# Second performer stage: stride planes in place of gathered patches, 64-row taps, statistics in batches of four units

## The chip, the cores and the metric

One Trainium2 chip, one core. The time is the device time of one execution in microseconds (us), compared as the median of several runs. All data is 32-bit float.

## The reference, cut to what matters

The kernel is a small vision network on 64 images of 3 x 84 x 84: an unfold (7x7, stride 4) and a first performer, an unfold (3x3, stride 2) and a second performer, an unfold and a projection, then two attention layers. The change is in the second unfold and second performer. There each image is a map of 64 channels on 21 x 21 points; each of the 121 tokens is a 3x3 patch at stride 2, so 576 features:

```python
t = _unfold(t, 3, 2, 1)               # (64, 121, 576)
h = _ln(x, n1g, n1b)                  # mean and variance over the 576 features
kqv = h @ kqvw + kqvb
kp, qp = (_prm_exp(k, wrand), _prm_exp(q, wrand))
D = jnp.einsum('btm,bm->bt', qp, jnp.sum(kp, 1))[..., None]
kptv = jnp.einsum('btd,btm->bdm', v, kp)
y = jnp.einsum('btm,bdm->btd', qp, kptv) / (D + 1e-08)
y = v + (y @ projw + projb)
h2 = _ln(y, n2g, n2b)
return y + (jax.nn.gelu(h2 @ w1 + b1, approximate=False) @ w2 + b2)
```

`_prm_exp(x, w)` is exp(x·w − |x|²/2)/√32, with 32 random features.

## The kernel before, in words

The program has five stages one after the other on the same engines: the first performer (`pe_one`, `act_one`, `dve_one`, `pool_one`), its MLP (`pe_mlp(pe, one)` and so on), the second performer (`pe_performer`, `act_performer`, `dve_performer`, `pool_performer`), its MLP, and the tail with the attentions. Each engine runs a list of instructions written by hand; semaphores (`k[...]`, `x_made[...]`) tie the lists together. Nothing is scheduled by a planner.

The layer norm is folded into the weights: the product of raw patches and `wcat` (column-centred, with the random features folded in) goes to PSUM with the mean as one more column (`MEAN`), and only the multiplication with 1/std and the bias are left to VectorE (`z`).

The second performer works in 16 units of four images. The maps of the first performer, padded to 23 x 23, stand in `y1_all` (in `late`): partitions 0 to 63 hold the channels of one image, 64 to 127 those of the next, so a unit is two pairs. Per unit, before:

- `gather_x`: ScalarE (`act_gather`, L661) makes the patches of the two images in the lower partitions, VectorE (`dve_gather`, L606) those in the upper ones, with 9 copies of 64 x 242 each, into `xbuf`. `TAPS` puts two of the nine taps above one another (rows 0 to 63 and 64 to 127), the ninth alone, so there are five slabs, 2420 columns in all.
- ScalarE squares all of it (`act_patches`, L673); VectorE adds the five slabs (`dve_taps`, L1144) into `tapsum`.
- TensorE, `pe_main`: for each of the four images five matmuls with 258 columns (L1514; four with 128 rows, one with 64), and one with a single column for the mean of squares (L1516).
- VectorE, for each half unit: mean and variance in four small operations (`dve_var`, L1115 to L1123), then GpSimd's power for 1/std (`pool_rstd`, L431), then `z` from PSUM (`dve_z`, L1134).
- ScalarE squares k and q (L631), VectorE sums them (`xd`, L1154) and adds (`arg`, L1162), ScalarE exponentiates (L640). TensorE: kv sums and the transposed q (`pe_kvq`, L1631, L1633); ScalarE copies both (L649, L650); TensorE `mp` (L1640), ScalarE copies it (L657); TensorE `y` (L1648); VectorE divides (`dve_back`, L1174 to L1179), GpSimd adds the residual (L441, L449) into `y_mem`. SyncE waits for the last `y` before it loads the weights of the tail.

These lists are two periods long and run in a hardware loop, with first and last units peeled (`periods`).

The first performer, which is not changed, already does several things that the new second one does: statistics through four matmuls with 32 columns (`pe_streams1`, L1527) in batches of four pairs, one power per batch (`pool_rstd1`, L485), and matmuls of 64 rows for two images in alternation (`pe_main1`, L1555; those with 128 rows are L1559). Its kv, q, mp and y matmuls are L1570, L1575, L1585 and L1598; it is written out in full, without a loop.

## Time and profile before

| | |
|---|---|
| median of 3 runs | 1297.43 us (1296.57 to 1304.65) |
| the profiled execution's own time | 1295.99 us |
| its span, first to last instruction | 1294.1 us |
| second performer, from the last output of the MLP before to the first sums of the MLP behind | 487.2 to 731.2 us of the span |
| mean granted TensorE clock | 0.936 |

Times in the rows count from the span's start. The profile gives for each engine its busy time, and for each idle time what ended it. A matmul of 32-bit floats stands in the trace as two records (LDWEIGHTS on PEld with MATMUL on PE, twice), a transpose as one. A record's duration contains the pipeline's delay, so the pace of matmuls is read from the starts, not from the durations.

### The profile page before, as it was taken

What the parts mean: (1) busy time and instruction counts of PE and PEld (TensorE: products, weight loads), DVE (VectorE), ACT (ScalarE), POOL (GpSimd) and SP (SyncE); (2) the same over time, 40 slices, a digit from 0 to 9 for tenths busy, and PEclk for the clock granted to TensorE, in tenths of its full rate; (3) what the DMA queues carried; (4) which work ended last, traced back from release to release, by engine and by line L of the source; (5) the groups of instructions that cost most, each with busy time, mean ns of one, the idle gap of its engine ahead of it and who ended that gap; (6) DMA issues with size and microseconds to landing.
All of it is one profiled execution on the core that took longest, in us unless ns stands there. A gap on an engine that the chain in (4) does not pass through costs nothing.

```text
span 1294.1 us, 24170 instructions
## 1 busy us (share of the span) xinstructions
PE 1096.5 (85%) x7632; PEld 853.3 (66%) x7632; DVE 926.5 (72%) x4060; ACT 644.0 (50%) x1605; POOL 456.1 (35%) x411
## 2 busy tenths in 40 slices
PE   2699999999885995899999656799989898989975
PEld 1467777776663663666666335688878888888864
DVE  2266666766666975788888523779999898989972
ACT  0235444445334884565655335446655565556421
POOL 1113444324426761121122421234534444454422
PEclk9999999999886996999999686789999999999987
DMA  5322222220000000000000010000000000000000
GB/s 149 98 69 72 67 79 68 69 66 2 1 1 1 1 1 1 1 1 0 0 0 1 31 46 1 1 4 3 5 5 3 5 3 5 3 5 3 7 7 6
DMA packets 20853, 28.69 MB, mean 22 GB/s; under 512 B 3759, under 2 KB 20208, under 8 KB 20786
## 3 DMA queue, kind: packets, MB, share of 16 engines
q1 hardware_dynamic: 19114, 25.07, 6.7%
q10 hardware_dynamic: 1672, 2.77, 0.8%
q8 instruction: 37, 0.61, 0.2%
q14 instruction: 30, 0.25, 0.1%
HBM read 26.01 MB, written 1.82 MB: 22 GB/s over the span
## 4 chain that ended last, share of the span: by engine, by line
PE 30%; DVE 28%; issue 21%; POOL 8%; ACT 6%; SPq 3%; DMA 2%; ACTq 2%; POOLq 0%; DVEq 0%
DVE work L1033 6%; PE psum L1559 5%; DVE late L1383 4%; PE psum L1555 4%; PE psum L1790 3%; POOL late L563 3%; DVE work L1144 2%; DVE late L1371 2%; DVE late L1303 2%; PE psum L1678 2%; PE psum L1692 2%; DMA late<-in_x 2%; ACT late L661 2%; SPq L413 2%; PE psum L1585 2%
## 5 line engine op out<-in xcount | busy, mean ns | idle before, releaser
L1514 PE MATMUL psum<-a_wcat,work 128*121 128x258 f32 (+1 forms) x640 | 170.6, 404 | 30.4 <-DVE work L1144 30.4
L563 POOL TENSOR_TENSOR late<-late,kmask 96x648 f32<-96x648 f32 x88 | 117.3, 1344 | 156.4 <-ACT late L862 156.1
L1033 DVE SCALAR_TENSOR_TENSOR work<-psum,rstd,work 126x256 f32<-126x256 f32 x256 | 108.8, 479 | 81.1 <-PE psum L1559 81.1
L1514 PEld LDWEIGHTS psum<-a_wcat,work 128*121 128x121 f32 (+1 forms) x640 | 112.1, 189 | 70.6 <-issue 35.7
L1559 PE MATMUL psum<-work,late 128*126 128x256 f32 x512 | 130.7, 399 | 0.0
L692 ACT ACTIVATE work<-work 126x512 f32<-126x512 f32 x64 | 40.6, 634 | 156.0 <-DVE work L1033 156.0
L1559 PEld LDWEIGHTS psum<-work,late 128*126 128x126 f32 x512 | 93.4, 192 | 34.1 <-issue 22.6
L1790 PE MATMUL psum<-late 96*108 96x216 f32 x528 | 105.0, 348 | 0.0
L1790 PEld LDWEIGHTS psum<-late 96*108 96x108 f32 x528 | 90.9, 175 | 4.9
L469 POOL TENSOR_TENSOR y_mem<-work 126x512 f32<-126x512 f32 x32 | 40.6, 1270 | 149.5 <-DVE work L1066 149.5
L431 POOL TENSOR_TENSOR rstd<-var_eps,neg_half 121x2 f32<-121x2 f32 x32 | 22.6, 706 | 186.3 <-DVE var_eps L1123 186.3
L1383 DVE MATCH_REPLACE8 late<-late 108x36 f32<-108x36 f32 x528 | 87.8, 180 | 0.0
L506 POOL TENSOR_TENSOR rstd_m<-var_eps_m,neg_half 126x8 f32<-126x8 f32 (+1 forms) x40 | 74.6, 1866 | 28.4 <-DVE var_eps_m L1232 28.1
L1371 DVE MAX8 late<-late 108x8 f32<-108x36 f32 x792 | 83.3, 181 | 1.0
L1144 DVE TENSOR_REDUCE work<-work 128x484 f32<-128x2420 f32 x16 | 72.5, 4533 | 2.3 <-ACT work L673 2.3
L1555 PE MATMUL psum<-work,late 64*126 64x256 f32 x512 | 73.2, 406 | 0.5 <-DVE a_b1c L999 0.5
L661 ACT ACTIVATE late<-y_mem 64x108 f32 (+1 forms) x198 | 61.8, 312 | 17.3 <-DVE qscale L1278 14.5
L661 ACT ACTIVATE work<-late 64x242 f32 (+1 forms) x144 | 63.4, 440 | 13.2 <-PE psum L1516 10.8
L556 POOL TENSOR_TENSOR late<-late,neg_half 108x1 f32<-108x1 f32 x44 | 23.9, 543 | 128.1 <-DVE late L1295 128.0
L1758 PE MATMUL psum<-late,work 97*96 97x108 f32 x352 | 67.3, 274 | 1.3 <-ACT late L852 0.9
L1723 PE MATMUL psum<-y_mem,late 128*108 128x192 f32 (+1 forms) x220 | 49.0, 345 | 21.2 <-ACT late L661 21.2
L1759 PE MATMUL psum<-late,work 96*96 96x108 f32 x352 | 65.3, 268 | 0.0
(219 smaller groups left out, 2679.6 us busy)
## 6 DMA issues: line engine op xcount, KB each, us to landing
late<-in_x SPq DMA_DIRECT2D x28, 346.5 KB
late<-in_x SPq DMA_DIRECT2D x28, 220.5 KB
late<-in_x SPq DMA_DIRECT2D x28, 110.2 KB
out<-late SPq DMA_DIRECT2D x22, 81.0 KB
late<-in_x ACTq DMA_DIRECT2D x4, 346.5 KB
late<-in_x ACTq DMA_DIRECT2D x4, 220.5 KB
work<-in_wqkv SPq DMA_DIRECT2D x2, 436.5 KB
y_mem<-in_a_w SPq DMA_DIRECT2D x1, 480.0 KB
```

The costliest lines, as they stand in the source:

```text
L506: nc.gpsimd.tensor_tensor(rstd_m[par][0:st.nt, :], var_eps_m[par][0:st.nt, :], neg_half[0:st.nt, :], ALU.pow).then_inc(m["rstd"], 1)
L563: nc.gpsimd.tensor_tensor(fr.kx[:, half, :].rearrange("p (i h t) -> p i h t", i=GI, h=6), keys.broadcast_to([HALF, GI, 6, T3]), kept.broad ...
L661: return nc.scalar.activation(dst, src, ACT.Copy)
L1033: last = nc.vector.scalar_tensor_tensor(out=z1[p % 2][0:NT1, 2 * c + i, 0:NW], in0=psum[0:NT1, 2 * i + h, at:at + NW], scalar=rstd1[b % 2] ...
L1144: nc.vector.tensor_reduce(tapsum[par][:, 0:NCH * T2].rearrange("p (c t) -> p c t", c=NCH), xsqbuf.rearrange("p (c k t) -> p c t k", c=NCH, ...
L1371: last = nc.vector.max(out=top[i][:, hd, :], in_=src[:, hd, :])
L1383: last = nc.vector.match_replace(out=found_in[i + 1][:, hd, :], in_to_replace=top[i][:, hd, :], in_values=src[:, hd, :], imm_value=-HUGE)
L1514: last = nc.tensor.matmul(psum[0:st.nt, c, 0:columns], patches(st, xbuf[par], c, kk), st.wcat_all[0:rows, kk, 0:columns], start=(kk == 0), ...
L1555: nc.tensor.matmul(dst(i, c), x[rows, 2, NT1 * c:NT1 * c + NT1], wb[rows, :], start=(c % 2 == 0), stop=False, skip_group_check=True)
L1559: last = nc.tensor.matmul(dst(i, c), x[:, i, NT1 * c:NT1 * c + NT1], wa[:, :], start=False, stop=True, skip_group_check=True)
L1758: nc.tensor.matmul(dst, w_qkv[:, 0, cols], fr.hnT[:, 0, :], start=True, stop=False)
L1790: last = nc.tensor.matmul(psum[0:GT, fr.narrow, 216 * half:216 * half + 216], fr.qx[:, half, GT * i:GT * i + GT], fr.kx[:, half, 216 * i:2 ...
```

## The change

The patches are not gathered any more. For each column offset kw the map is copied into a plane: even map rows (12 x 11 points, used by kh = 0 and 2) by VectorE, odd ones (11 x 11, for kh = 1) by ScalarE, with all 128 partitions and both pairs in one copy, so three copies per engine and unit. Each of the nine taps is a contiguous piece of 121 columns of a plane (`plane_at`). A tap has 64 rows, so the main product has nine matmuls per image, and those of the pair's two images alternate between rows 0 to 63 and 64 to 127 and between two PSUM banks. As each image needs the weights of every tap on its own rows, a second copy of `wcat` with the halves exchanged (`swapped`) is made by two DMAs on SyncE's queue. Mean and mean of squares come from the maps: ScalarE squares the two maps of a unit (128 x 1058), four matmuls of 32 columns add over channels with `hot` for one unit of four, ScalarE copies the sums of four units, VectorE adds the 3 x 3 windows in four operations, one transpose brings the tokens onto the partitions; variance and power follow once for 16 images. q is kept in two halves of 64 rows, so `y` is two matmuls of 64 rows with 130 columns. The semaphores count on from the first performer's values instead of being advanced by SyncE. All is written out in full, without a loop. Buffers in `work` are laid out anew; the tail's `wqkv` and `wproj` go to other places in it.

```diff
-            sp.wait_ge(k["y"], two.k0 + two.units)
+            sp.wait_ge(w["mlp_set"], 2)
+            for lower, taps in ((0, NTAP - 1), (EMB, NTAP)):
+                sp.dma_start(swapped[lower:lower + EMB, 0:taps, :],
+                             two.wcat_all[EMB - lower:P - lower, 0:taps, 0:MEAN]).then_inc(x_made["swapped"], 16)
+            sp.wait_ge(*k2("y", UNITS2))
...
+        def pool_rstd2(pool, b):
+            pool.wait_ge(*k2("var_eps", b + 1))
...
+            nc.gpsimd.tensor_tensor(rstd2[b % 2][0:T2, :, :], var_eps2[0:T2, :, :],
+                                    half1[0:T2, 0:16].rearrange("p (a i) -> p a i", a=2), ALU.pow).then_inc(k["rstd"], 1)
...
+        def plane_at(kh, kw):
+            return kw * EVEN + kh // 2 * S2 if kh % 2 == 0 else 3 * EVEN + kw * ODD
+
+        def make_planes(eng, copy, u, kh, rows):
+
+            if u >= 2:
+                eng.wait_ge(*k2("main", 2 * (u - 1)))
+            maps = y1_all[:, 2 * u:2 * u + 2, :].rearrange("p n (r c) -> p n r c", c=PAD1)
+            for kw in range(3):
+                at = plane_at(kh, kw)
+                last = copy(planes[u % 2][:, :, at:at + rows * S2].rearrange("p n (r c) -> p n r c", c=S2),
+                            maps[:, :, kh:kh + 2 * rows - 1:2, kw:kw + 2 * S2 - 1:2])
+            last.then_inc(k["taps"] if kh else x_made["even"], 1)
...
+            nc.gpsimd.memset(summap, 0.0)
+            nc.gpsimd.memset(mp, 0.0).then_inc(x_made["set"], 1)
             nc.gpsimd.memset(y2_all, 0.0).then_inc(zeroed, 1)
...
+        def act_square2(act, u):
+            if u >= 2:
+                act.wait_ge(*k2("streams", u - 1))
+            nc.scalar.activation(msq[u % 2], y1_all[:, 2 * u:2 * u + 2, :], ACT.Square).then_inc(k["xsq"], 1)
...
+        def act_two(act):
+            act.wait_ge(x_made["set"], 2)
+            make_planes(act, act_copy, 0, 1, S2)
+            act_square2(act, 0)
+            for u in range(-AHEAD2, UNITS2 + 1):
+                if 0 <= u - 1:
+                    act_squares2(act, u - 1)
+                if u + AHEAD2 + 1 < UNITS2:
+                    act_square2(act, u + AHEAD2 + 1)
+                if 0 <= u - 1:
+                    act_exp2(act, u - 1)
+                if 0 < u + 1 < UNITS2:
+                    make_planes(act, act_copy, u + 1, 1, S2)
+                if 0 <= u - 1:
+                    act_copies2(act, u - 1)
+                    act_mp2(act, u - 1)
+                if u + AHEAD2 < UNITS2 and (u + AHEAD2) % 4 == 3:
+                    act_sums2(act, (u + AHEAD2) // 4)
...
+        def dve_two(dve):
+            make_planes(dve, nc.vector.tensor_copy, 0, 0, S2 + 1)
+            for u in range(-1, UNITS2 + 2):
+                if 0 <= u - 1 < UNITS2:
+                    dve_xd2(dve, u - 1)
+                    dve_arg2(dve, u - 1)
+                if 0 < u + 1 < UNITS2:
+                    make_planes(dve, nc.vector.tensor_copy, u + 1, 0, S2 + 1)
+                if (u + 1) % 4 == 0 and u + 1 < UNITS2:
+                    dve_window(dve, (u + 1) // 4)
+                if 0 <= u < UNITS2:
+                    dve_z2(dve, u, 0)
+                if 0 <= u - 2:
+                    dve_back2(dve, u - 2)
+                if (u + 1) % 4 == 0 and u + 1 < UNITS2:
+                    dve_var2(dve, (u + 1) // 4)
+                if 0 <= u < UNITS2:
+                    dve_z2(dve, u, 1)
...
+        def pe_streams2(pe, u):
+
+            i, b = u % 4, u // 4
+            pe.wait_ge(*k2("xsq", u + 1))
...
+            for g in range(4):
+                src = y1_all[:, 2 * u + g % 2, :] if g >= 2 else msq[u % 2][:, g % 2, :]
+                last = nc.tensor.matmul(psum[32 * g:32 * g + 32, 7, 0:T1], hot[:, 32 * i:32 * i + 32],
+                                        src.rearrange("p (r c) -> p r c", c=PAD1)[:, 1:1 + S1, 1:1 + S1],
+                                        start=(i == 0), stop=(i == 3), skip_group_check=True)
...
+            taps = [(kk, upper, tap) for kk, pair in enumerate(TAPS) for upper, tap in enumerate(pair)]
+            for n, (kk, upper, tap) in enumerate(taps):
+                at = plane_at(*tap)
+                for i in range(2):
+                    rows = slice(EMB * i, EMB * i + EMB)
+                    weights = two.wcat_all if i == upper else swapped
+                    last = nc.tensor.matmul(psum[0:T2, 2 * h + i, 0:MEAN], planes[u % 2][rows, h, at:at + T2],
+                                            weights[rows, kk, 0:MEAN], start=(n == 0), stop=(n == len(taps) - 1),
+                                            skip_group_check=True)
...
+        def pe_two(pe):
+            pe.wait_ge(x_made["swapped"], 32)
+            for u in range(-AHEAD2, UNITS2 + 2):
+                if u == -1:
+                    pe_main2(pe, 0, 0)
+                if 0 < u < UNITS2:
+                    pe_main2(pe, u, 0)
+                if 0 <= u - 2:
+                    pe_y2(pe, u - 2)
+                if (u + 1) % 4 == 0 and 0 <= u + 1 < UNITS2:
+                    pe_select2(pe, (u + 1) // 4)
+                if 0 <= u < UNITS2:
+                    pe_main2(pe, u, 1)
+                if 0 <= u - 1 < UNITS2:
+                    pe_kvq2(pe, u - 1)
+                if u + AHEAD2 < UNITS2:
+                    pe_streams2(pe, u + AHEAD2)
+                if 0 <= u - 1 < UNITS2:
+                    pe_mp2(pe, u - 1)
```

TensorE's list in the middle of the second performer, before: one period of the loop but its last chunk (L1514 and L1516 are `pe_main`, L1631 and L1633 `pe_kvq`, L1640 `pe_mp`, L1648 `pe_y`).

```order
510 L1514 MATMUL psum<-a_wcat,work 121x258 x5
511 L1516 MATMUL psum<-a_inv,work 121x1
512 L1627 REGISTER_ALU
513 L1631 MATMUL psum<-work 65x32 x4
514 L1633 MATMUL psum<-ident,work 128x121
515 L1510 REGISTER_ALU
516 L1514 MATMUL psum<-a_wcat,work 121x258 x5
517 L1516 MATMUL psum<-a_inv,work 121x1
518 L1640 MATMUL psum<-a_paug,work 128x65
```

The same engine in the same place now, from the end of one half unit's main product over what stands between it and the next (L1625 is `pe_main2`, L1636 and L1638 `pe_kvq2`, L1601 `pe_streams2`, L1644 `pe_mp2`; ten rows of L1625 as these make a half unit of 18 matmuls).

```order
653 L1625 MATMUL psum<-swapped,work 121x257 x2
654 L1625 MATMUL psum<-a_wcat,work 121x257 x2
655 L1625 MATMUL psum<-swapped,work 121x257
656 L1636 MATMUL psum<-work 65x32 x4
657 L1638 MATMUL psum<-ident,work 128x121
658 L1601 MATMUL psum<-work,hot 32x441 x2
659 L1601 MATMUL psum<-late,hot 32x441 x2
660 L1644 MATMUL psum<-a_paug,work 128x65
661 L1625 MATMUL psum<-a_wcat,work 121x257
```

The single-column matmul behind every chunk is gone, and the kv, q and mp matmuls, which stood between chunks, now stand together once per unit with the four sums of a later unit among them.

VectorE's list before, from one half unit's `z` to the next (L1144 is `dve_taps`, L1162 `arg`).

```order
499 L1154 TENSOR_REDUCE xd<-work 121x8
500 L1134 SCALAR_TENSOR_TENSOR work<-psum,rstd,a_bias 121x257 x2
501 L1141 REGISTER_ALU
502 L1144 TENSOR_REDUCE work<-work 128x484
503 L1162 SCALAR_TENSOR_TENSOR work<-xd,work 121x256
504 L1114 REGISTER_ALU
505 L1115 COPY stat<-psum 121x4
```

VectorE's list now, one whole unit without statistics (L1156 `xd`, L1163 `arg`, L461 `make_planes`, L1147 `z`, L1173 to L1179 `dve_back2`).

```order
446 L1156 TENSOR_REDUCE xd<-work 121x8
447 L1163 SCALAR_TENSOR_TENSOR work<-xd,work 121x256
448 L461 COPY work<-late 128x2x132 x3
449 L1147 SCALAR_TENSOR_TENSOR work<-psum,rstd_1,a_bias 121x257 x2
450 L1173 TENSOR_SCALAR den<-psum 121x4
451 L1175 RECIPROCAL rec<-den 121x4
452 L1179 TENSOR_TENSOR work<-psum,rec 121x256
453 L1147 SCALAR_TENSOR_TENSOR work<-psum,rstd_1,a_bias 121x257 x2
```

The sum over the slabs between `z` and `arg` is gone, and so are the nine patch copies; three plane copies stand ahead of the first `z`.

## Rows read from the trace of the kernel before

**Rows 1.** Windows: stretch, length, busy PE, PEld, DVE, ACT, POOL, clock, DMA.
```profile
567.00:594.00 27.00, 25.11 (x124) 17.63 (x123) 23.36 (x55) 16.84 (x37) 5.56 (x9) 1.00 0.00 0
```
**Rows 2.** Timeline of VectorE over one unit: start, length, instruction, idle before.
```profile
661.65 0.88 DVE L1134 SCALAR_TENSOR_TENSOR work<-psum,rstd,a_bias 121x257 f32<-121x257 f32 x2 [0.30 <-POOL rstd L431]
662.45 4.53 DVE L1144 TENSOR_REDUCE work<-work 128x484 f32<-128x2420 f32 x1
...
669.80 2.66 DVE L606 COPY work<-late 64x242 f32 x9
673.39 0.16 DVE L1115 COPY stat<-psum 121x4 f32<-121x4 f32 x1 [0.93 <-PE psum L1516]
...
675.07 0.88 DVE L1134 SCALAR_TENSOR_TENSOR work<-psum,rstd,a_bias 121x257 f32<-121x257 f32 x2 [0.28 <-POOL rstd L431]
```
**Rows 3.** Timeline of all engines, 683 to 694 us (one chunk and the next unit's start).
```profile
683.95 2.54 PE L1514 MATMUL psum<-a_wcat,work 128*121 128x258 f32 x10
...
685.78 0.28 PEld L1514 LDWEIGHTS psum<-a_wcat,work 64*121 64x121 f32 x2 [0.34 <-issue]
686.10 2.21 ACT L673 ACTIVATE work<-work 128x2420 f32<-128x2420 f32 x1
686.41 0.28 PEld L1516 LDWEIGHTS psum<-a_inv,work 128*121 128x121 f32 x2 [0.34 <-issue]
...
686.89 2.58 PE L1514 MATMUL psum<-a_wcat,work 128*121 128x258 f32 x10
...
693.87 0.48 PE L1514 MATMUL psum<-a_wcat,work 128*121 128x258 f32 x1 [0.88 <-DVE work L1144]
```
**Rows 4.** First performer, timeline of TensorE, 300 to 311 us; last row: narrower stretch.
```profile
300.64 0.58 PE L1527 MATMUL psum<-work 96*32 96x462 f32 x2
...
301.86 0.66 PE L1585 MATMUL psum<-a_paug,work 65*128 65x65 f32 x4 [0.24 <-ACT work L712]
302.45 1.13 PE L1555 MATMUL psum<-work,late 64*126 64x256 f32 x8
303.51 1.99 PE L1559 MATMUL psum<-work,late 128*126 128x256 f32 x8
305.44 0.72 PE L1598 MATMUL psum<-work 64*126 64x130 f32 x8
305.99 1.03 PE L1555 MATMUL psum<-work,late 64*126 64x256 f32 x8
306.94 1.99 PE L1559 MATMUL psum<-work,late 128*126 128x256 f32 x8
308.77 1.08 PE L1570 MATMUL psum<-work 126*65 126x32 f32 x16
309.69 0.41 PE L1575 MATMUL psum<-ident,work 126*128 126x126 f32 x2
...
305.99 0.59 PE L1555 MATMUL psum<-work,late 64*126 64x256 f32 x4
```
**Rows 5.** The stage's start, timeline from 487 us, and one window (as rows 1).
```profile
487.22 4.04 ACT L661 ACTIVATE work<-late 64x242 f32<-64x242 f32 x9
...
501.43 4.94 PE L1514 MATMUL psum<-a_wcat,work 128*121 128x258 f32 x10 [14.91 <-DVE work L1144]
...
513.21 0.88 DVE L1134 SCALAR_TENSOR_TENSOR work<-psum,rstd,a_bias 121x257 f32<-121x257 f32 x2 [0.88 <-POOL rstd L431]
...
508.00:511.00 3.00, 3.00 (x8) 1.74 (x7) 0.00 (x0) 0.00 (x0) 0.00 (x0) 0.55 0.00 0
```
**Rows 6.** GpSimd's power: 32 columns (first performer), 8 columns (MLP), timeline.
```profile
214.11 5.44 POOL L485 TENSOR_TENSOR rstd<-var_eps,half 126x32 f32<-126x32 f32 x1 [0.57 <-DVE var_eps L1085]
...
478.16 2.01 POOL L506 TENSOR_TENSOR rstd_m<-var_eps_m,neg_half 126x8 f32<-126x8 f32 x1 [0.33 <-DVE var_eps_m L1232]
```
**Rows 7.** The stage's end, timeline of VectorE.
```profile
721.38 0.88 DVE L1134 SCALAR_TENSOR_TENSOR work<-psum,rstd,a_bias 121x257 f32<-121x257 f32 x2 [0.18 <-POOL rstd L431]
...
731.18 0.69 DVE L1220 TENSOR_REDUCE sum<-y_mem 121x8 f32<-121x512 f32 x1 [0.82 <-POOL y_mem L449]
```

More of the change, by code:

```diff
@@ L608, in gather_ops @@
             return last
-        def gather_x(eng, copy, done, j, par, i):
-            n = nth(j, par)
-            if not peeled(j):
-                eng.wait_ge(k["main"], NCH * (n + (two.k0 - 1)))
-            src = y1_all[:, bass.ds(n * 2, 2), :].rearrange("p n (r c) -> p n r c", c=PAD1)
-            x = xbuf[par].rearrange("p (n i k r c) -> p n i k r c", i=2, k=NTAP, c=S2, n=2)
-            gather_ops(copy, lambda row, kk: x[row:row + EMB, :, i, kk, :, :], src, S2, i).then_inc(done, 1)
         def gather_g(copy, it, i):
```

432 lines of the change are left out of this document (185 added, 247 removed).

## The prediction

> **What bounds the kernel now.** I read the windows first, then VectorE's timeline, then TensorE's. The reader is to see in the windows [rows 1] that two engines are close to full in the middle of the stage: TensorE 25.11 of 27 us, VectorE 23.36, while ScalarE has 16.84 and GpSimd 5.56, at the full granted clock. In VectorE's timeline [rows 2] one unit lasts from 661.65 to 675.07, 13.42 us. Two pieces stand out: the sum over the slabs, 4.53 us, and nine patch copies, 2.66 us. It also waits 0.93 us for TensorE's last chunk. TensorE's timeline [rows 3] shows the other side: it waits 0.88 us for the sum over the slabs at each new unit, and otherwise works, but not well. From one chunk's start (683.95) to the next (686.89) are 2.94 us, of which ten matmul records at full width would need 2.2. The rest is around the changes of shape: PEld stands idle 0.34 us before the 64-row tap and again before the single column. So the stage is a ring of both engines, and the path through it holds nearly all of TensorE's list (12.5 us of 13.42).
>
> **TensorE after the change.** The first performer already runs what is new, so the prices come from there [rows 4]. Matmuls of 64 rows that alternate between halves run side by side: four records last 0.59 us, eight last 1.03, so two more pairs of records cost 0.44, or 0.22 us a pair. The full-width matmuls behind them (306.94 to 308.77, eight records) cost 0.23 each. A pair of 64-row records thus costs what one full-width record does. The new main product of a unit has 9 taps x 4 images = 36 matmuls = 72 records = 36 pairs: 36 x 0.22 = 7.9 us. Per unit I add: `y` with four records, half of L1598's 0.55 (305.44 to 305.99), 0.28; kv with eight records, half of L1570's 0.92 (308.77 to 309.69), 0.46; one transpose, half of 0.41, 0.2; the four sums and the wait for ScalarE's copy behind them, 300.64 to 301.86, 1.22; `mp` with two records, half of 0.59 (301.86 to 302.45), 0.3. Going from 64 rows to full width and back costs something at each crossing: the alternating run of four pairs takes 0.95 to the next start against 0.88 at pace, and the first record behind a change starts its follower 0.1 later; I take 0.3 for both crossings. Sum 10.7. Every fourth unit has one more transpose between 64-row runs, 0.4 at most, 0.1 a unit. Period: 10.8 us, against 13.42.
>
> Row and page differ here in size. The rows show 0.34 us of idle PEld per change of shape in the old list [rows 3], but only some 0.1 to 0.2 us lost per crossing in the first performer's starts [rows 4]. The Trainium skill ("TensorEngine Tiling (Array Packing)", Key Properties) says that changing the tiling mode, not just the tile, drains the engine. By that rule all four changes of a new unit (into kv, into the 32-column sums, into `mp`, back to 64 rows) would cost the 0.34 of rows 3, some 0.7 a unit more than I have and 11 us in all, which would give 1256; the sum above goes by the starts in rows 4.
>
> **The other engines, which must hide.** VectorE has 23.36/27 x 13.42 = 11.6 us a unit. The slab sum (4.53), the copies (2.66) and eight small statistics of 0.16 (1.3) go, leaving 3.1 to 3.7. Three plane copies of 128 x 264 come: from the nearest row, 2.66/9 = 0.30 for 242 columns, 0.32 each, 1.0; if copies over all 128 partitions cost twice that, 2.0. Windows and variance for four units are eight operations between 0.16 and 0.4, some 2.5 us, 0.6 a unit. Together 5 to 6.5 us of 10.8. ScalarE has 8.4 a unit; nine copies (4.04, [rows 5]) and the square (2.21, [rows 3]) go, leaving 2.1; three plane copies (3/9 of 4.04 = 1.35, or 2.7 if twice), a square of 1058 columns (between 1.0 by proportion and 2.21) and a quarter of one 441-column copy come: about 4.8, at most 7. Both are hidden behind TensorE even at the upper ends, as long as the order lets them. Order: `arg` no longer stands behind the slab sum. Behind the end of a unit's second half on TensorE come `z` (0.9), the ScalarE copies of kv, q and `mp` of the unit before, then squares, `xd`, `arg` and exp; that chain ends some 6 us after it. TensorE asks for exp only after kv, sums and `mp` of the unit before and two half products, 3 + 8 = 11 us. Planes are made a unit ahead; the statistics of four units are ready five units ahead. I count nothing for these. GpSimd's power is 2.01 us at 8 columns and 5.44 at 32 [rows 6]; at 16 I take 3.2, once in four units, hidden except in the start.
>
> The DMA work: SyncE's 30 semaphore increments at the change of stage go (it is waited for by nobody there), two copies of `wcat` into `swapped` are issued behind SyncE's last input loads in the first performer and are done some 100 us before they are used. If they were not, the start would show it. The extra fills of GpSimd at the very start end before VectorE's first work, which waits for weights. Zero for both.
>
> **The start of the stage.** Before: ScalarE begins at 487.22, TensorE at 501.43, at half the clock (ten records last 4.94 us instead of 2.54), the clock rises near the end of the window 508 to 511 (mean 0.55), and the first `z` is at 513.21 [rows 5]. Now: two small fills on GpSimd, 488.2; odd planes 1.35 and the first square 1.1 on ScalarE, 490.6. Then four rounds of square and sums; at half the clock a round of sums is twice 0.85 (1.22 less 0.24 of waiting and 0.1 of delay, [rows 4]), so 1.7 a round, 497.4. TensorE goes straight into the first half product; if the clock rises some 9 us after it starts to work, as before, that is near 500, so a third of the product runs at half speed: end 503. Selection, four small operations (0.8), power (3.2): first `z` at 507.6, done 508.5. TensorE meanwhile does sums and the second half. The second unit's product starts at 509.6. From there 14 periods of 10.8 (151.2) lead to the last unit's, and half, `y`, half (8.2) to its end: 669.0.
>
> **The end.** Before, from the last `z` (721.38) to the MLP's first sum (731.18) are 9.8 us [rows 7], a chain of small steps through all engines; the new chain has the same steps. Last `z` at 669.3, MLP at 679.1 instead of 731.18: 52.1 us less. What follows (MLP, the tail's weights loaded when the last `y` is done, the tail) hangs on that moment and shifts with it. The profiled execution took 1295.99, so 1243.9; the median of the runs is 1.4 above it: 1245.3.
>
> **Rivals.**
> (1) TensorE's list is the bound but its round trips show: `mp` waits for ScalarE's copies that stand behind three plane copies, `y` for `yn`, each crossing drains. Against it: ScalarE is idle more than a third of the unit. For it: the first performer, built the same way, does show 0.24 us before `mp` [rows 4], and the page's drain rule adds 0.7. With 1.4 us more a unit, 12.2: 15 x 1.4 = 21 more, 1266. It would still be faster.
> (2) The alternating pairs do not stay side by side over a run of 36 records, but go one after another; then a unit costs 7.9 more, 18.7 instead of 13.42: (18.7 - 10.8) x 15.5 = 122 more than the forecast, 1368, slower. It decides from the point where more than a third of the pairs are serial (10.8 + 2.6 = 13.4). For it: no run in the trace is longer than eight records, and 36 records in 3.9 us come with as many weight loads. Against it: the sixteen records of L1570 start every 0.058 us on average, so issuing is not the limit at 0.11, and nothing in the run of eight slows down [rows 4]. The Trainium skill ("TensorEngine Tiling (Array Packing)", Gotcha 1) says that different row tiles cannot access the same PSUM bank at the same time. Here the two images of a pair go to banks 2h and 2h+1, as they do to different banks in L1555, so that rule would not make them serial.
> (3) The ring stays with VectorE or ScalarE: a plane copy with stride 2 in both dimensions over 128 partitions costs several times what the 64-row copies did, and the period stays at 13.4. Against it: the old copies have the same strides and 242 columns at 0.30 and 0.45 us. Only the start's gain of 5 us would be left: 1292, within 1%.
> (4) The pieces between the runs are shorter than I count, since the copy hides `mp`'s wait and the start's clock rises sooner: period 10.3, 1237.
>
> **How the numbers follow.** Forecast with a period between 10.5 and 11.5: 0.73, time 1245.3. Rival 1: 0.12; rival 4: 0.08; rival 3: 0.03; rival 2: 0.04. The range 1234 to 1267 takes in rivals 1 and 4 and leaves out under 0.2. One per cent is about what a measurement of this kernel can tell, 13 us here: faster by more 0.93 (forecast, 1, 4), within 1% 0.03 (3), slower 0.04 (2).
>
> **What would show it.** Right: TensorE busy above 95% in the middle, its 36-record runs 3.9 to 4.0 us long from first start to the next instruction, a period near 10.8, VectorE and ScalarE under 60%, first `z` near 508, last `y` near 678, every later stage the same length. Wrong: L1625's records in one run starting 0.22 apart each; PE idle before `kvq` for exp or before the first half for planes; a first half at half clock to its end; a tail that grew.

## The result, and the profile after

The changed kernel takes 1234.92 us (median of 4 runs, 1234.12 to 1235.83), the kernel before 1297.0 us (median of 4). The ratio is 0.9509, 95% interval 0.9473 to 0.9545: 62 us less. The profiled execution took 1234.12 us, its span is 1232.3 us. The forecast was 1245.3: direction and mechanism as said, the gain 10 us larger. Two terms were sized too large, what stands between TensorE's products and the time at half clock at the stage's start; smaller misses the other way took a part of it back.

| us of the span | before | forecast | after |
|---|---|---|---|
| stage begins (first work on the maps) | 487.22 | 487.2 | 486.83 |
| second unit's main product starts | | 509.6 | 505.65 |
| last half product ends, last `z` starts | 721.38 | 669.0, 669.3 | 659.80, 659.92 |
| first sum of the MLP behind | 731.18 | 679.1 | 670.95 |
| from there to the end | 562.9 | 562.9 | 561.4 |

The windows of the kernel after, middle of the stage and then its start: stretch, length, busy PE, PEld, DVE, ACT, POOL, granted clock, DMA.

```profile
540.00:567.00 27.00, 27.00 (x259) 21.29 (x261) 11.64 (x35) 10.54 (x30) 3.28 (x5) 1.00 0.01 1
567.00:594.00 27.00, 26.01 (x237) 19.83 (x235) 12.52 (x38) 13.22 (x36) 6.20 (x6) 1.00 0.01 2
...
490.00:493.00 3.00, 3.00 (x20) 0.68 (x17) 2.73 (x2) 1.83 (x3) 2.38 (x1) 0.51 0.00 0
493.00:494.00 1.00, 0.98 (x8) 0.00 (x0) 0.00 (x0) 1.00 (x1) 0.00 (x0) 0.78 0.00 0
494.00:496.00 2.00, 1.92 (x18) 1.09 (x20) 0.33 (x1) 1.99 (x4) 0.00 (x0) 1.00 0.03 8
```

TensorE is busy for all 27 us of the first window, against 25.11 in [rows 1], and VectorE has fallen from 23.36 to 11.64. In the second window 1 us of TensorE is missing, of which more below. At the start the clock is at its lower level (1.2 GHz) from 490.0 to 493.4 only; in [rows 5] it was still there at 508.

TensorE's timeline over one ordinary unit, 547.74 to 557.93: start, length, instruction.

```profile
547.74 0.47 PE L1625 MATMUL psum<-a_wcat,work 64*121 64x257 f32 x1
547.75 0.47 PE L1625 MATMUL psum<-swapped,work 64*121 64x257 f32 x1
548.06 0.38 PE L1625 MATMUL psum<-a_wcat,work 64*121 64x257 f32 x1
...
551.74 0.39 PE L1654 MATMUL psum<-work 64*121 64x130 f32 x4
551.97 0.38 PE L1625 MATMUL psum<-a_wcat,work 64*121 64x257 f32 x1
...
555.96 0.66 PE L1636 MATMUL psum<-work 121*65 121x32 f32 x8
556.46 0.30 PE L1638 MATMUL psum<-ident,work 121*128 121x121 f32 x1
556.69 0.56 PE L1601 MATMUL psum<-work,hot 128*32 128x441 f32 x2
...
557.56 0.44 PE L1644 MATMUL psum<-a_paug,work 65*128 65x65 f32 x2
557.93 0.48 PE L1625 MATMUL psum<-a_wcat,work 64*121 64x257 f32 x1
```

Two half products of 4.00 us each (547.74 to 551.74; 551.97 to 555.96), 36 records of 64 rows in each, two always starting together: 0.222 us a pair, as in the first performer [rows 4]. `y` takes 0.22, and everything from kv to the next unit 1.97 (555.96 to 557.93). The unit is 10.19 us, against 13.42 in [rows 2]; units behind the last sums (L1601 gone) are 9.90. In these TensorE waits for ScalarE's copies ahead of `mp`, a wait that the sums cover in the others:

```profile
621.51 0.44 PE L1644 MATMUL psum<-a_paug,work 65*128 65x65 f32 x2 [0.52 <-ACT work L667]
```

Three times in the stage a unit holds the statistics of four units and is longer. TensorE's timeline there:

```profile
572.12 0.39 PE L1654 MATMUL psum<-work 64*121 64x130 f32 x4
573.50 0.37 PE L1609 MATMUL psum<-ident,work 128*121 128x128 f32 x1 [0.99 <-DVE work L1119]
573.80 0.47 PE L1625 MATMUL psum<-a_wcat,work 64*121 64x257 f32 x1
```

And VectorE's over the same time:

```profile
570.24 0.69 DVE L1156 TENSOR_REDUCE xd<-work 121x8 f32<-121x512 f32 x1 [3.09 <-ACT work L651]
570.96 0.42 DVE L1163 SCALAR_TENSOR_TENSOR work<-xd,work 121x256 f32<-121x256 f32 x1
571.30 0.71 DVE L461 COPY work<-late 128x264 f32<-128x264 f32 x3
571.93 0.41 DVE L1109 TENSOR_TENSOR work<-work 128x253 f32<-128x253 f32 x1
...
573.16 0.28 DVE L1119 TENSOR_TENSOR work<-work 128x121 f32<-128x121 f32 x1
573.36 0.87 DVE L1147 SCALAR_TENSOR_TENSOR work<-psum,rstd,a_bias 121x257 f32<-121x257 f32 x2
```

The transpose of the window sums (L1609) stands between `y` and the second half product and waits 0.99 us for VectorE's window additions (1.5 us from L1109 to L1119). VectorE's list has `xd`, `arg` and the planes ahead of them, and `xd` itself waits 3.09 us for ScalarE's squares. The units from 525.81, 568.12 and 610.42 last 11.75, 11.74 and 11.46 instead of 10.19.

At the stage's end, timeline of all engines:

```profile
659.92 0.88 DVE L1147 SCALAR_TENSOR_TENSOR work<-psum,rstd,a_bias 121x257 f32<-121x257 f32 x2 [2.41 <-PE psum L1625]
...
661.12 0.44 PE L1644 MATMUL psum<-a_paug,work 65*128 65x65 f32 x2 [0.52 <-ACT work L667]
661.59 0.90 ACT L673 ACTIVATE work<-psum 32x65 f32<-32x65 f32 x4 [0.53 <-PE psum L1644]
662.51 0.63 ACT L651 ACTIVATE work<-work 121x512 f32<-121x512 f32 x1
...
670.95 0.69 DVE L1207 TENSOR_REDUCE sum<-y_mem 121x8 f32<-121x512 f32 x1 [0.82 <-POOL y_mem L448]
```

From the last `z` (659.92) to the MLP are 11.0 us, where [rows 7] had 9.8. The last squares (L651) need only `z`, which is done at 660.80, but start at 662.51: in ScalarE's list they stand behind the `mp` copies of the unit before (L673), and those wait for a matmul that waits for ScalarE itself.

### The profile page after: what moved, and what is told of

The parts are those of the page before. It is cut to its first block, busy times and chain, and to the rows that moved or that the text cites. A ratio compares the mean times of both kernels' runs of the same rounds, so it can differ in the third digit from the quotient of the medians.

```text
span 1232.3 us, 24369 instructions
## 1 busy us (share of the span) xinstructions
PE 1056.5 (86%) x8180; PEld 838.6 (68%) x8180; DVE 816.0 (66%) x3850; ACT 584.0 (47%) x1513; POOL 445.9 (36%) x387
## 4 chain that ended last, share of the span: by engine, by line
PE 42%; DVE 27%; issue 11%; ACT 6%; POOL 6%; SPq 3%; DMA 2%; ACTq 2%; DVEq 0%; POOLq 0%
PE psum L1625 9%; DVE work L1032 7%; PE psum L1528 5%; DVE late L1367 4%; PE psum L1524 4%; PE psum L1802 3%; POOL late L577 3%; DVE late L1355 2%; DVE late L1287 2%; PE psum L1690 2%; PE psum L1704 2%; DMA late<-in_x 2%; SPq L416 2%; ACT late L633 2%; PE psum L1554 2%
## 5 line engine op out<-in xcount | busy, mean ns | idle before, releaser
L1625 PE MATMUL psum<-swapped,work 64*121 64x257 f32 x576 | 131.8, 380 | 0.0
L1625 PE MATMUL psum<-a_wcat,work 64*121 64x257 f32 x576 | 131.8, 380 | 0.0
L1625 PEld LDWEIGHTS psum<-a_wcat,work 64*121 64x121 f32 x576 | 101.4, 180 | 11.2 <-issue 2.2
L1625 PEld LDWEIGHTS psum<-swapped,work 64*121 64x121 f32 x576 | 101.4, 180 | 7.7
L485 POOL TENSOR_TENSOR work<-work,a_pjb 126x512 f32<-126x512 f32 x32 | 38.0, 1189 | 67.4 <-DVE work L1032 67.4
```

The lines of the kernel that those rows point to most:

```text
L1625: last = nc.tensor.matmul(psum[0:T2, 2 * h + i, 0:MEAN], planes[u % 2][rows, h, at:at + T2], weights[rows, kk, 0:MEAN], start=(n == 0), st ...
```

## The experiments

Each kernel ran with the kernel before beside it on the same chip, whose time is given. "Stage" is the time from the first work on the maps to the MLP behind, taken from each profile: 243.96 us before, 184.12 after. It leaves out that what lies ahead of the stage ends up to 4 us earlier or later from one execution to the next. It comes from one profile per kernel; how well it repeats is seen in the two kernels without statistics below, whose TensorE has the same work and never waits in the middle: 217.98 and 217.96 us.

### Are the pairs side by side?

```diff
-            for n, (kk, upper, tap) in enumerate(taps):
-                at = plane_at(*tap)
-                for i in range(2):
+            for i in range(2):
+                for n, (kk, upper, tap) in enumerate(taps):
+                    at = plane_at(*tap)
```

The same 36 records in another order: all of one image, then all of the other.

> The new kernel with the two image loops of the main product exchanged: nine taps of one image on rows 0 to 63, then nine of the other on rows 64 to 127, so that no two neighbouring matmuls lie side by side except at the seam. Theory 1 (the gain is TensorE's, from pairs that run side by side): 72 records a unit start 0.215 us apart instead of 36 pairs, 7.7 us more a unit, 16 units: about 1235 + 123 = 1358. Theory 2 (the gain is VectorE's relief, TensorE's form matters little): under 1260.

Measured: 1380.99 us (one run, before beside it 1300.67). Windows of this kernel:

```profile
580.00:607.00 27.00, 27.00 (x165) 21.94 (x161) 6.30 (x19) 5.25 (x15) 1.96 (x3) 1.00 0.00 1
...
700.00:727.00 27.00, 26.48 (x82) 20.52 (x81) 4.17 (x12) 3.43 (x11) 1.32 (x2) 0.50 0.00 1
```

And TensorE's timeline:

```profile
626.18 0.59 PE L1625 MATMUL psum<-a_wcat,work 64*121 64x257 f32 x2
626.62 0.59 PE L1625 MATMUL psum<-swapped,work 64*121 64x257 f32 x2
627.05 0.59 PE L1625 MATMUL psum<-a_wcat,work 64*121 64x257 f32 x2
```

Two records of one image now take 0.435 us, 0.217 each, so what took one place takes two. A unit is 15.91 us, longer than the 13.42 before. The 72 records of a unit with `y` last 13.94 us (625.22 to 639.16), some 64 places of 0.217 and not 72, because around each change from one image to the other neighbouring records still run side by side; so the price is 5.7 us a unit and not the 7.7 expected. TensorE is as "busy" as in the kernel after (27.00 of 27) with 165 matmul records in the place of 259: the busy share doesn't tell whether pairs run side by side, the starts do. At the full clock that makes some 92 us for 16 units. The time is 146 us more: in the unit that begins at 689.60 the clock fell to its lower level and stayed there to the stage's end; a unit now lasts up to 29.79 us, some 54 us more in four units. That was not expected (last section). Theory 2 is out; that Theory 1's 1358 came near is luck, since a smaller price of the order and an unforeseen clock make up for one another.

### What did VectorE's relief give, and what TensorE's new list?

Five kernels are made from the one before without its statistics: ScalarE's square is cut to one column, the sum over the slabs becomes a copy of one column, and `tapsum` holds ones, so the variance is a constant.

```diff
-            nc.scalar.activation(xsqbuf, xbuf[par], ACT.Square).then_inc(k["xsq"], 1)
+            nc.scalar.activation(xsqbuf[:, 0:1], xbuf[par][:, 0:1], ACT.Square).then_inc(k["xsq"], 1)
...
-            nc.vector.tensor_reduce(
-                tapsum[par][:, 0:NCH * T2].rearrange("p (c t) -> p c t", c=NCH),
-                xsqbuf.rearrange("p (c k t) -> p c t k", c=NCH, k=NTAP), AX_X, ALU.add).then_inc(k["taps"], 1)
+            nc.vector.tensor_copy(tapsum[par][:, 0:1], xsqbuf[:, 0:1]).then_inc(k["taps"], 1)
```

> The kernel before, leaving out the squares of the patches on ScalarE and the sum over the slabs on VectorE (4.53 us a unit); each is replaced by one column. The mean of squares is then taken of a constant. Theory 1: TensorE's list, 12.5 of 13.42 us a unit, stays, so a unit cannot fall below some 12.4; with a shorter start 1297 - 16 x 1 - 6 = about 1275. Theory 2: the unit falls by the 4.5 us, to 9: about 1225.

The second of them also makes one patch copy on each engine in the place of nine (the other patches stay those of the peeled units):

```diff
-            gather_ops(copy, lambda row, kk: x[row:row + EMB, :, i, kk, :, :], src, S2, i).then_inc(done, 1)
+            gather_ops(copy, lambda row, kk: x[row:row + EMB, :, i, kk, :, :], src, S2, i,
+                       TAPS if peeled(j) else TAPS[-1:]).then_inc(done, 1)
```

> As the kernel before without squares and slab sum, and from the third unit on with one patch copy on each of ScalarE and VectorE instead of nine (patches of old units are used again). Theory 1: TensorE is the bound of the old form once it waits for nobody; the unit stays at 12 to 12.4, within 8 us of the run that leaves out the statistics alone. Theory 2: VectorE loses 2.4 us a unit more, so some 35 us less than that run.

Measured: 1269.19 and 1269.42 us (one run each, before beside them 1300.67). Windows of the first:

```profile
567.00:594.00 27.00, 27.00 (x134) 18.91 (x133) 15.89 (x58) 13.55 (x37) 5.93 (x9) 1.00 0.00 0
```

Both have a unit of 12.29 us, TensorE without a gap. Relieving VectorE alone gives 1.13 of the 3.2 us a unit, and emptying it further gives nothing more. The other 2.1 must come from TensorE's own list. TensorE's timeline of the first shows where they might be:

```profile
595.08 0.28 PEld L1514 LDWEIGHTS psum<-a_wcat,work 64*121 64x121 f32 x2 [0.34 <-issue]
595.70 0.28 PEld L1516 LDWEIGHTS psum<-a_inv,work 128*121 128x121 f32 x2 [0.34 <-issue]
```

So three more kernels on the same base. One makes the ninth tap a matmul over all 128 rows; the upper half of that slab and of its weights is zero, so nothing is computed otherwise:

```diff
         def krows(st, kk):
-            return EMB * len(TAPS[kk])
+            return P
```

> The kernel before without squares and slab sum, as the second experiment, and with the ninth tap as a matmul of 128 rows (its upper rows are zero in patches and weights, so the product is the same). TensorE then changes shape less often. Theory 1a (the changes of shape are most of what TensorE gained): the two records of that tap go from 0.31 to 0.215 us each and a gap of 0.1 goes, 0.3 us a chunk, 1.2 a unit: 12.3 to 11.1, time 1269 - 19 = 1250. Theory 1b (what TensorE gained is the side by side of 64-row pairs, the shape changes cost little): the same within 3 us, 1269.

One leaves out the single column (the mean of squares is then not computed at all):

```diff
-            nc.tensor.matmul(psum[0:st.nt, c, SQ:SQ + 1], tapsum[par][0:st.kp, st.nt * c:st.nt * c + st.nt],
-                             st.inv[:, 0:1], start=True, stop=True).then_inc(k["main"], 1)
+            last.then_inc(k["main"], 1)
```

> The kernel before without squares and slab sum and also without the single-column matmul of the mean of squares (the column that VectorE reads keeps old values). Its two records take 0.23 us from start to the next start in each of four chunks: at least 0.9 us a unit, 1269 - 15 = 1254; if the change of shape around it goes as well, 1.6 a unit, 1243.

And one does both.

> Both edits of the two runs before on the kernel before without statistics: TensorE's old product in one shape throughout, 40 full records a unit and kv, q, mp, y between. 40 x 0.216 = 8.65 plus about 1.5 for the rest, a unit of 10.2: as long as a unit of the new kernel. Theory 1a: 1269 - 16 x 2.1 = 1235. Theory 1b: not under 1250.

Measured (one run each; before beside the last three 1297.1, beside the first 1300.67), with the stage and the unit from the profiles:

| without statistics | time | stage | unit |
|---|---|---|---|
| as it was | 1269.19 | 217.98 | 12.29 |
| without the single column | 1254.66 | 204.37 | 11.45 |
| ninth tap over 128 rows | 1240.43 | 192.08 | 10.77 |
| both | 1230.23 | 179.49 | 10.0 |

TensorE's timeline with the ninth tap over 128 rows:

```profile
594.43 2.35 PE L1514 MATMUL psum<-a_wcat,work 128*121 128x258 f32 x10
596.62 0.27 PE L1516 MATMUL psum<-a_inv,work 128*121 128x1 f32 x2
596.75 0.41 PE L1640 MATMUL psum<-a_paug,work 65*128 65x65 f32 x2
```

A chunk is 2.32 us (594.43 to 596.75), and the idle PEld before the ninth tap and the single column is gone. The edit multiplies 64 rows of zeros more per chunk and takes 1.52 us off each unit: 0.38 a chunk, 0.19 for each of its two changes of shape. This was more than either theory had for it. The last of the four has no 64-row matmul and no single column in its main product, and its unit is already shorter than the changed kernel's; but it computes no mean of squares at all, and the fair partner is the changed kernel's unit without sums, 9.90.

The accounts of a unit can now be closed. Without VectorE's part it goes from 12.29 to 10.19: 1.52 less for the ninth tap's shape, 0.77 less for the single column (10.77 to 10.0), 0.74 less because 36 pairs stand in the place of 40 full-width records (2 x 4.00 against 4 x 2.185, half of 4.37 us for 20 records), and 0.93 more for what stands between the products (2.19 against 1.26). The four sums take up 0.87 of that in the timeline, but where they are missing only 0.29 comes back, because the wait ahead of `mp` shows instead.

### The change of shape alone

Is the edit of one line enough? The kernel before with nothing but the `krows` edit, statistics and gather as they were.

> The kernel before with one part alone: its ninth tap is a matmul over all 128 rows (the upper 64 rows of that slab are zero, and so are those rows of the weights), so that TensorE changes shape twice less in each chunk; statistics, gather and slab sum as in the kernel before. The unit before is 13.42 us. Theory A (VectorE's list with its slab sum is in the ring and sets most of the pace; TensorE's shorter chunks turn mostly into waiting for the sum): the unit goes down by less than a third of the 1.7 us that the same edit took off where VectorE was relieved, that is to 12.9 to 13.4, and the time is 1288 to 1297, TensorE's idle time ahead of a new unit grows. Theory B (TensorE's list alone is the path, VectorE only follows): the whole 1.7 us a unit comes, unit 11.7, time near 1269.

Measured: 1286.15 us (1284.53 to 1287.7, 4 runs), ratio 0.9914 (0.9897 to 0.9932), 2 us below the range of Theory A. The stage is 232.37. Its waits, 540 to 690 us: what waited, for whom, us in total, times, longest:

```profile
POOL rstd L431 <- DVE var_eps L1123: 120.7, 24, 6.3
ACT work L640 <- DVE work L1162: 52.9, 12, 5.7
PE psum L1514 <- DVE work L1144: 12.4, 12, 1.7
...
PEld psum L1648 <- ACT work L657: 7.3, 11, 0.7
```

Units alternate between 12.65 and 12.8 to 13.1, 12.8 in the mean: 0.7 less, between the two theories (0.6 at most, or 1.7, which should have been the measured 1.52) and much nearer to the first, as is the time. TensorE now waits for the slab sum (L1144), and its `y` for ScalarE's copy of `mp` (L657); VectorE is busy for 24.8 of 27 us. The two halves of the change need one another: of the stage, VectorE's relief alone takes 26.0 us, the tap's shape alone 11.6, both together 51.9 (243.96 to 192.08). In the twelve units from the fourth on these are 13.4, 8.0 and 31.6. Nearly all of the other half of the 26.0 lies ahead of them: without the squares and the slab sum TensorE's first product starts 7.8 us behind the stage's start (487.90 to 495.72) and not 14.2.

### VectorE's slack

The changed kernel with the old sum over slabs given back to VectorE once a unit (over other data, its result unused), behind `arg`:

```diff
                     dve_arg2(dve, u - 1)
+                    nc.vector.tensor_reduce(unused[:, :].rearrange("p (c t) -> p c t", c=NCH),
+                                            late[:, 0:NCH * NTAP * T2].rearrange("p (c k t) -> p c t k", c=NCH, k=NTAP),
+                                            AX_X, ALU.add)
```

> The new kernel with a sum of the old size (128 x 484 of 128 x 2420, 4.53 us) put on VectorE in every unit behind arg, its result unused. Theory 1: VectorE has 4.7 us idle a unit and no one waits for it within some 4 us, so the time grows by at most 15 us: 1235 to 1250. Theory 2: nearly all of 16 x 4.5 = 72 us comes back: about 1305.

Measured: 1258.13 us (one run, before beside it 1300.67), 23 more than after, where 15 at most were expected. Ordinary units are still 10.19 us: the whole 4.5 us hide there, as forecast. But the three with statistics are 18.72, 17.97 and 19.01. All three waits of the transpose have grown from 1 to 5.4 us:

```profile
585.40 0.57 PE L1613 MATMUL psum<-ident,work 128*121 128x128 f32 x1 [5.43 <-DVE work L1120]
```

and in each of them the clock is at its lower level for 6.8 us, of which the last 3.8 to 6.4 lie behind the wait, as the windows show for this one:

```profile
585.00:588.00 3.00, 2.60 (x11) 1.98 (x13) 2.79 (x11) 0.00 (x0) 0.64 (x1) 0.50 0.00 0
588.00:591.00 3.00, 3.00 (x24) 2.43 (x24) 0.04 (x1) 0.00 (x0) 2.88 (x1) 0.81 0.00 0
591.00:594.00 3.00, 3.00 (x30) 1.69 (x29) 0.88 (x2) 0.77 (x4) 0.72 (x2) 1.00 0.01 3
```

So of VectorE's list only what stands ahead of the window additions in the units with statistics is on the path, and there 4.5 us of work cost 6.2 to 7.6 us a time.

### The window first, and the start in another order

One kernel moves the window additions ahead of `xd`:

```diff
             for u in range(-1, UNITS2 + 2):
+                if (u + 1) % 4 == 0 and u + 1 < UNITS2:
+                    dve_window(dve, (u + 1) // 4)
                 if 0 <= u - 1 < UNITS2:
                     dve_xd2(dve, u - 1)
...
-                if (u + 1) % 4 == 0 and u + 1 < UNITS2:
-                    dve_window(dve, (u + 1) // 4)
```

> The new kernel with VectorE's four window additions ahead of xd and arg instead of behind the plane copies. Theory: in the three later units with statistics TensorE's transpose waits 1.0 us for them (573.50 in the trace), so a unit with statistics costs 11.7 us against 10.2; without the wait 3 x 1.0 = 3 us less, 1232. Rival (the transpose costs this much by itself, as one more change of shape): no change, 1235.

One lets ScalarE square the first maps before it makes the first planes, so that TensorE's sums begin earlier:

```diff
         def act_two(act):
-            act.wait_ge(x_made["set"], 2)
-            make_planes(act, act_copy, 0, 1, S2)
             act_square2(act, 0)
             for u in range(-AHEAD2, UNITS2 + 1):
+                if u == 1 - AHEAD2:
+                    make_planes(act, act_copy, 0, 1, S2)
+                    act.wait_ge(x_made["set"], 2)
```

> The new kernel with the first square on ScalarE ahead of its three plane copies and without the wait for GpSimd's two fills there. Theory: TensorE's first sums start at 488.0 instead of 489.85; the clock then stands at half for less of the start or not at all; first half product 1.8 to 3.5 us earlier: 1231.5 to 1233. Rival (the start is paced by ScalarE's plane copies all the same): 1235.

One does both.

> Both edits of the two runs before. If they are independent their gains add: 1235 - 3 - 2.5 = 1229.5.

And one does the opposite at the start: TensorE's first sums wait for two more zeroings of `y2_all` on GpSimd.

```diff
+            for i in range(2):
+                nc.gpsimd.memset(y2_all, 0.0).then_inc(x_made["hold"], 1)
+                pool.wait_ge(x_made["hold"], i + 1)
...
+            pe.wait_ge(zeroed, 3)
```

> The new kernel with TensorE held at the start of the stage until GpSimd has filled the map for the last stage three times (about 502 us of the span, an idle time of 16 us as in the kernel before, instead of 3.7). Theory A (the clock rises some 9 us after TensorE takes up work after such an idle time, as in the kernel before): half clock to about 511, the first half product ends near 513.7, 14.6 us later than in the new kernel, time 1249.5. Theory B (it rises 3.5 us after the start of work, whatever the idle time, as in the new kernel): half clock to about 505.7, the product ends near 511.4, time 1247.

| | time (range, runs) | ratio to before (95%) | stage |
|---|---|---|---|
| after | 1234.92 (1234.12 to 1235.83, 4) | 0.9509 (0.9473 to 0.9545) | 184.12 |
| window first | 1231.62 (1229.54 to 1234.05, 4) | 0.9483 (0.9447 to 0.9519) | 181.11 |
| start | 1232.12 (1230.75 to 1233.29, 4) | 0.9477 (0.9441 to 0.9513) | 182.06 |
| both | 1229.02 (1228.08 to 1231.17, 6) | 0.9461 (0.9433 to 0.9488) | 178.88 |
| held | 1250.18 (1 run) | | 196.76 |

These four are from one chip, whose kernel before has 1301.33 (11 runs); "after" was timed on another. The intervals of the ratios overlap, so each step alone isn't proven by the times; the stages in the profiles, 3.0, 2.1 and 5.2 us shorter, are.

With the window first, TensorE's timeline shows the wait gone:

```profile
570.19 0.39 PE L1654 MATMUL psum<-work 64*121 64x130 f32 x4
570.51 0.37 PE L1609 MATMUL psum<-ident,work 128*121 128x128 f32 x1
```

The three units last 10.68, 10.69 and 10.40 instead of 11.75, 11.74 and 11.46: 3.2 us.

In the kernel with the new start the clock is not lowered at all, as its window from the stage's start on shows:

```profile
488.00:499.00 11.00, 7.97 (x68) 4.22 (x68) 7.32 (x7) 8.18 (x12) 5.52 (x3) 1.00 0.00 1
```

Its first half product starts 6.05 us behind the stage's start (489.58 to 495.63), after 8.13 (486.83 to 494.96) in the changed kernel. TensorE's idle time ahead of the sums was 1.93 us instead of 3.72. The kernel with both edits has the same 1.93 and no lowered clock either; the three others with 3.72 or 3.73 (loops exchanged, slab sum given back, window first) all have it.

In the held kernel TensorE began 15.3 us behind the stage's start instead of 3.0, as long as both theories assumed (502 less 486.83). The stage itself began 2.6 us later, and that lengthens the time but not the stage. The stage grew by 12.6 us, 0.3 more than the hold: near the 12.3 that Theory B has for the end of the first half product, and not Theory A's 14.6. Its windows:

```profile
500.00:509.00 9.00, 4.23 (x24) 0.91 (x24) 0.00 (x0) 2.09 (x2) 4.67 (x1) 0.50 0.00 0
509.00:510.00 1.00, 1.00 (x12) 0.25 (x8) 0.00 (x0) 0.61 (x2) 0.00 (x0) 0.72 0.00 0
```

TensorE worked from 504.77, and the clock rose within the window 509 to 510: some 4.8 us, where the changed kernel had 3.6 (489.85 to 493.4) and the kernel before 9.3 (501.43 to about 510.7). The length of the idle time doesn't explain this, as it was 16.0, 3.7 and 14.9 us. The profiles of the other kernels put it down to what TensorE does next. With the old chunks and their 64-row tap the rise took 9.3 us (14.9 idle before) and 8.8 to 9.0 (8.5 idle, the kernels without statistics); with the ninth tap over 128 rows 5.9 (14.9 idle, 503.52 to 509.4) and 5.5 to 5.6 (8.5 idle, 494.21 to 499.7 in one); with the sums first 3.4 to 4.8. Why is open.

## Why the prediction came out as it did

**The step that failed.** The sum had 2.8 us a unit for the pieces between the main products, and 2.19 was measured; beside it, the start had half the clock for 9 us of TensorE's work, and it was 3.6. The 14 periods were 10.42 us in the mean, 10.19 for ordinary units, below the 10.5 to 11.5 that the prediction gave its own forecast with a chance of 0.73. What came was its rival 4, given 0.08: shorter pieces, because ScalarE's copy hides behind the sums, and a clock that rises sooner.

**What bounded the kernel: right.** Two engines near their limits in a ring. Relieving VectorE alone brings 26.0 us of the stage's 59.8, the shape of the ninth tap alone 11.6, both together 51.9.

**The main product: right.** 36 pairs at 0.22 were to be 7.9 us a unit; measured 8.0. The exchanged loops show that this is all due to the pairs: 15.91 us a unit without them. Rival 2 (serial, 1368) was excluded in the changed kernel. Its price at the full clock was 5.7 us a unit and not 7.9; the 1380.99 holds another 54 us from the lowered clock.

**The pieces between the products: the term that was too large.** They were 2.8 with the crossings; measured 2.19. Most of it is the sums with the wait behind them: 1.22 taken from the first performer, of which 0.24 there was a wait for ScalarE and 0.1 delay. Here 0.87 us pass from the first sum to `mp` (556.69 to 557.56), and the whole effect of the sums on a unit is 0.29 (10.19 against 9.90), because ScalarE's copies of kv and q run meanwhile and `mp` would wait for them anyway (the 0.52 at 621.51). Rival 4 named this ("the copy hides `mp`'s wait"). Over 14 periods: 7.1 us at the ordinary units' rate, 0.9 more where there are no sums, and 0.2 for the first, which has no `y`.

**The statistics every fourth unit: too small.** "0.4 at most" was for the transpose and its crossings, and the kernel with the window first shows 0.5 for them (10.68 less 10.19). But "the statistics of four units are ready five units ahead. I count nothing for these" was wrong about the last step: the sums are ready early, the window additions are not. They stand behind `xd`, and cost 1.0 us more each time. With both, 4.4 us for the three units instead of the 1.4 that 0.1 a unit makes.

Together the periods came to 145.9 us (505.65 to 651.58) instead of 151.2: -7.1, -1.1 and +3.0.

**The start: right in its steps, wrong on the clock.** "If the clock rises some 9 us after it starts to work, as before" carried over one value from one place, and from TensorE's old list: the same list with the padded tap needs 5.9. Measured 3.6. The sums were done 2.4 us sooner (497.4 forecast, 494.96 measured, 0.75 of which because they began sooner), and the first half product ran at the upper level throughout, 4.1 us instead of 5.6. Together 4.0 us: 505.65 instead of 509.6. The price of GpSimd's power at 16 columns, 3.2, was 3.03; the plane copies, 1.0 and 1.35, were 0.71 to 0.74 and 1.08 to 1.10 for three, so nothing near the doubling that I had allowed for over 128 partitions. Rival 3 is excluded. The one exception is VectorE's first three, 5.90 us beside GpSimd's fill (last section); they end at 492.73, ahead of their first use at 494.96, so here they cost nothing.

**The end: too small by 1.2.** "The new chain has the same steps": it has, but in another order on ScalarE, with the last squares 1.7 us behind `z`. The last `y`, shorter by 0.4 until VectorE can start (0.84 against 1.26 us), gives some of it back.

**The sum.** -4.0 (start), -5.3 (periods), +1.2 (end) and -0.2 for the shorter step to the last `z` make -8.2: 679.1 forecast, 670.95 measured. A further 1.5 lies behind the stage. That part differs by as much between the kernels here, none of which changes it (559.8 to 564.2), so no cause is given for it.

**Shape changes.** The old chunk's two changes cost 0.19 us each, shown by the edit that took them away; the 0.34 of idle PEld beside each overstates them, since TensorE has matmuls in flight meanwhile. The prediction had put all of a chunk's 2.94 us beyond 2.2 down to them; 0.38 of that is theirs, and the rest is the single column and the `mp` matmul that stands between the two chunks of [rows 3]. In the changed kernel a crossing shows as 0.31 instead of 0.22 to the second pair (547.75 to 548.06). The Trainium skill ("TensorEngine Tiling (Array Packing)", Key Properties) says that changing the mode drains the engine. The runs here agree that a change costs, and no more than that: at 0.34 for each of four in a unit the prediction had 1256, and the time was 1234.92. That isn't a measure of the changes alone, as the 1256 also held the terms above that were too large.

What I had not seen is how much of the gain this is. The forecast priced the new list correctly in its main product and left open what made the old one long. In the kernels without statistics the padded tap takes 25.9 us off the stage (217.98 to 192.08) without a single pair, and leaving out the single column, which a kernel with statistics has to pay for in another way, 12.6 more (to 179.49). The pairs make the main product another 0.74 shorter, but nearly all of it goes again between the products: 9.90 us for a unit of the changed kernel without sums, 10.0 for the old list in one shape.

**Left open.** Two things were not attacked: the late squares at the stage's end, and `mp`'s wait for ScalarE. The weight loads of `mp` wait for it 10.7 us in total over the stage, 0.7 at a time, but its matmuls only 2.6, five times 0.5, where no sums stand ahead of them. Releasing `mp` by the copy of kv alone was not tried, because the copy of q and `mp`'s product share a PSUM bank. Of the kernels tried, the one with both edits, 1229.02 us, is the fastest of those that leave nothing out.

## What to carry to other kernels

Read an engine's list for changes of shape before reading it for work: a short matmul of another row count inside a chain can cost more than the same matmul padded with zeros to full height, and this shows in the starts, not in the busy share. When two engines hold a ring, price each side's relief alone and both together; here they gave 26, 12 and 52 us. A step that is "ready long ahead" is so only as far as its last instruction's place in its engine's list allows: follow it there, and take a clock's rise after an idle time only from a row where TensorE then does the same work.

## What the runs showed of the hardware that was not expected

- With the pairs run one after another, the granted clock fell to its lower level (0.50) at 691.5 us and stayed there for the rest of the stage, some 125 us, at 26.48 of 27 us busy. Since 520 us TensorE had had one idle time, the 0.52 us ahead of `mp` in the first unit without sums, 2.3 us before the fall:

```profile
689.23 0.44 PE L1644 MATMUL psum<-a_paug,work 65*128 65x65 f32 x2 [0.52 <-ACT work L667]
```

  The units before it, with 128-row sums in each, had the full clock throughout; the fall came 19 us behind the last of these sums (672.1). The changed kernel's units without sums (from 610.42 on) have the same idle time and no sums either, with pairs side by side, and kept the full clock, so these two are not enough; nor is the exchanged order alone, which had had the full clock for nearly 200 us. What has a part in it was not tried.
- After a start from idle the clock came up between 3.4 and 9.3 us behind TensorE's first matmul, and that went more with what TensorE then did than with how long it had been idle (the section on the start has the rows). Two profiles with an idle time of 1.9 us ahead of the sums kept the clock up altogether; four with 3.7 did not.
- A single wait of 5.4 us in a busy stage brought the clock down for 6.8 us, so that 4.5 us of added work cost 6.2 to 7.6 us of time.
- A 64-row tap padded to 128 rows of zeros made each chunk 0.38 us shorter.
- VectorE's strided copies are many times slower beside a fill on GpSimd. The same three plane copies that take 0.71 us in the middle of the stage took, in the changed kernel and then in the held one with its longer fills:

```profile
486.83 5.90 DVE L461 COPY work<-late 128x264 f32<-128x264 f32 x3 [6.32 <-ACT late L800]
487.48 4.90 POOL L553 MEMSET y_mem<- 128x5577 f32 x1
...
489.46 10.53 DVE L461 COPY work<-late 128x264 f32<-128x264 f32 x3 [6.32 <-ACT late L803]
490.11 9.73 POOL L554 MEMSET y_mem<- 128x5577 f32 x2
```

  In the kernel before, the first nine patch copies took 6.15 us beside such a fill and 2.66 elsewhere. In the new order of the start the planes are ready at 495.48, 0.15 us before TensorE's first half product, so a still earlier start could run into this.
